# Value products of two attention units issued together, with four unit buffers and a 17-column value tile

## The edit

TensorE issues no value product in odd units; in each even unit n it issues those of units n-2 and n-1, one behind the other. `PR` has four unit buffers instead of three, and ScalarE's wait follows that. The value tile has 17 columns a head (16 values and the ones) instead of 32, so the product writes 17 rows of `OB` for each head, and `OB` is set to zero once ahead of the loop. The float32 buffer of the query and key projection, `qkf`, has three parts instead of four.

```diff
+PR_UNITS = 4
...
-        qkf = sb("qkf", [P, 4, HALF])
+        qkf = sb("qkf", [P, 3, HALF])
...
-        VS = sb("VS", [P, 2, NT, 32, 4])
-        PR = sb("PR", [P, 3, 4, HALF])
+        VS = sb("VS", [P, 2, NT, DH + 1, 4])
+        PR = sb("PR", [P, PR_UNITS, 4, HALF])
...
                 for x in range(4):
-                    mm = nc.tensor.matmul(OB[32 * x:32 * x + 32, t0 - HALF * h:t0 - HALF * h + w],
-                                          VS[:, q % 2, j, :, x], PR[:, n % 3, x, 0:w], start=(j == 0), stop=end)
+                    mm = nc.tensor.matmul(OB[32 * x:32 * x + DH + 1, t0 - HALF * h:t0 - HALF * h + w],
+                                          VS[:, q % 2, j, :, x], PR[:, n % PR_UNITS, x, 0:w], start=(j == 0), stop=end)
                 mm.then_inc(s_pv, 1)
...
-                        elif kind == "values":
-                            if n:
-                                values(b, n - 1)
-                            elif not start:
-                                values(b - 1, UB - 1)
+                        elif kind == "values" and n % 2 == 0:
+                            for m in (n - 2, n - 1):
+                                if n:
+                                    values(b, m)
+                                elif not start:
+                                    values(b - 1, UB + m)
...
             def after():
+                values(B - 1, UB - 2)
                 values(B - 1, UB - 1)
...
-                if part == 0 and not (isinstance(b, int) and b == 0 and n < 3):
-                    act.wait_ge(s_pv, UB * b + (n - 2))
+                if part == 0 and not (isinstance(b, int) and b == 0 and n < PR_UNITS):
+                    act.wait_ge(s_pv, UB * b + (n - PR_UNITS + 1))
...
-                    nc.scalar.activation(PR[:, n % 3, h0:h0 + nh, 0:w], src, ACT.Exp).then_inc(s_exp, 1)
+                    nc.scalar.activation(PR[:, n % PR_UNITS, h0:h0 + nh, 0:w], src, ACT.Exp).then_inc(s_exp, 1)
...
-                    if not (isinstance(b, int) and b == 0 and k < 4):
-                        act.wait_ge(s_split, 8 * b + (k - 3))
+                    if not (isinstance(b, int) and b == 0 and k < 3):
+                        act.wait_ge(s_split, 8 * b + (k - 2))
...
-                nc.vector.memset(VS[:, :, :, DH:32, :], 1.0)
+                nc.vector.memset(VS[:, :, :, DH:DH + 1, :], 1.0)
+                nc.vector.memset(OB[:, :], 0.0)
```

More of the change, by code:

```diff
@@ L808, in piece @@
                     scale = DH ** -0.5 if o < 2 else 1.0
-                    nc.scalar.activation(qkf[:, k % 4, :], SH[:, :], ACT.Identity, bias=qk_bias[:, o:o + 1], scale=scale)
+                    nc.scalar.activation(qkf[:, k % 3, :], SH[:, :], ACT.Identity, bias=qk_bias[:, o:o + 1], scale=scale)
                     nc.scalar.activation(parts[:, k // 2 % 2, 0, HALF * half:HALF * half + HALF], SH[:, :], ACT.Identity,
@@ L814, in piece @@
                     half = k % 2
-                    nc.scalar.activation(parts[:, k // 2 % 2, 1, HALF * half:HALF * half + HALF], qkf[:, k % 4, :], ACT.Copy)\
+                    nc.scalar.activation(parts[:, k // 2 % 2, 1, HALF * half:HALF * half + HALF], qkf[:, k % 3, :], ACT.Copy)\
                         .then_inc(s_mid, 1)
@@ L886, in mask @@
                 alone.wait_ge(s_exp, GROUPS_B * b + (GROUPS_Q * q + GROUP_OF[u] + len(unit_groups(h, j))))
-                block_ = PR[:, n % 3, :, 0:P]
+                block_ = PR[:, n % PR_UNITS, :, 0:P]
                 nc.gpsimd.affine_select(out=block_, in_=block_, compare_op=ALU.is_ge, fill=0.0, base=0,
@@ L893, in rest @@
                 read(alone, "qk", b, k)
-                f = qkf[:, k % 4, :]
+                f = qkf[:, k % 3, :]
                 t = slice(HALF * (k % 2), HALF * (k % 2) + HALF)
@@ L901, in last_part @@
                 t = slice(HALF * (k % 2), HALF * (k % 2) + HALF)
-                nc.gpsimd.tensor_tensor(parts[:, k // 2 % 2, 2, t], qkf[:, k % 4, :], parts[:, k // 2 % 2, 1, t], ALU.subtract)\
+                nc.gpsimd.tensor_tensor(parts[:, k // 2 % 2, 2, t], qkf[:, k % 3, :], parts[:, k // 2 % 2, 1, t], ALU.subtract)\
                     .then_inc(s_split, 1)
```

## The computation

```python
scores = jnp.einsum('bhtd,bhsd->bhts', q, k) * scale
scores = jnp.where(causal, -jnp.inf, scores)
attn = jax.nn.softmax(scores, axis=-1)
seq_out = jnp.einsum('bhts,bhsd->bhtd', attn, v)
...
x = x + _L0_attn_ref(_layernorm(x, axis=-1), ...)
x = x + _L0_ffn_ref(_layernorm(x, axis=-1), ...)
```

## Baseline

| | before |
|---|---|
| median of 3 runs, us | 4370.88 (4367.06 to 4371.99) |
| profiled execution, time in us | 4376.43 |
| profiled execution, span in us | 4374.7 |
| TensorE (PE) busy over the span, us | 3552.3 (81%) |
| VectorE (DVE) busy, us | 2874.6 (66%) |
| ScalarE (ACT) busy, us | 1911.4 (44%) |
| GpSimd (POOL) busy, us | 1932.9 (44%) |
| value products (L623), matmuls and their mean | 6144, 531 ns |
| in 1000 to 1240 us: PE / DVE / ACT / POOL busy, us | 217.28 / 168.85 / 123.56 / 109.16 |
| in 1000 to 1240 us: granted TensorE clock | 0.96 |

### Its profile

How to read it: one execution, slowest core, us unless ns; L and a number is a source line. 1 busy time by engine, 2 the same in 40 slices (tenths; PEclk the granted TensorE clock), 3 DMA queues, 4 the chain that set the end, 5 groups by cost and what they waited for, 6 DMA issues and landing times. The chain is left out here.

```text
span 4374.7 us, 75816 instructions
## 1 busy us (share of the span) xinstructions
PE 3552.3 (81%) x20578; PEld 1801.5 (41%) x20578; DVE 2874.6 (66%) x5580; ACT 1911.4 (44%) x3907; POOL 1932.9 (44%) x2024
## 2 busy tenths in 40 slices
PE   4689989899989898998989898989898987314555
PEld 2244444444444444444444444444444443103343
DVE  2567677776767676767676767676767674486443
ACT  2064546454545454555555555545454544001111
POOL 5144535444444445353536262626262621006776
PEclk8699999999999999999999999999999998557667
DMA  3415252626152525252535352535252521203333
GB/s 78 62 42 107 72 105 67 110 64 110 59 112 51 117 59 116 61 107 69 105 72 102 74 102 74 102 74 100 70 107 62 112 69 37 79 24 100 114 109 89
DMA packets 262616, 365.91 MB, mean 84 GB/s; under 512 B 93627, under 2 KB 195627, under 8 KB 249808
## 3 DMA queue, kind: packets, MB, share of 16 engines
q1 hardware_dynamic: 245840, 321.95, 34.4%
q0 software_dynamic: 16384, 39.09, 3.1%
HBM read 219.04 MB, written 151.58 MB: 85 GB/s over the span
## 5 line engine op out<-in xcount | busy, mean ns | idle before, releaser
L1065 DVE TENSOR_REDUCE mx<-MX 128x1 f32<-128x512 f32 (+3 forms) x2432 | 1529.7, 656 | 619.9 <-PE MX L639 382.2
L772 ACT ACTIVATE PR<-ES 128x512 f32<-128x512 f32 (+2 forms) x2688 | 1336.5, 539 | 1192.2 <-PE ES L605 1184.6
L636 PE MATMUL MX<-KS,QS 96*128 96x512 bf16 (+3 forms) x3072 | 980.8, 344 | 214.3 <-DVE mx L1065 208.5
L605 PE MATMUL ES<-QS,KS 99*128 99x512 bf16 (+3 forms) x3072 | 963.1, 340 | 76.3 <-issue 59.1
L888 POOL TENSOR_SCALAR_AFFINE_SELECT PR<-PR 128x512 f32<-128x512 f32 x512 | 343.6, 671 | 1352.7 <-ACT PR L772 1349.3
L623 PE MATMUL OB<-PR,VS 128*32 128x512 f32 (+3 forms) x6144 | 703.5, 531 | 36.4 <-POOL PR L888 36.3
L636 PEld LDWEIGHTS MX<-KS,QS 96*128 96x128 bf16 x3072 | 303.2, 100 | 820.9 <-DVE mx L1065 579.9
L605 PEld LDWEIGHTS ES<-QS,KS 99*128 99x128 bf16 x3072 | 294.0, 100 | 332.2 <-issue 134.5
L639 PE MATMUL MX<-causal,ident 128*128 128x128 bf16 x2048 | 411.2, 226 | 0.0
L1395 ACT ACTIVATE gotT<-TP 128x256 f32<-128x256 f32 x128 | 49.1, 383 | 571.4 <-PE TP L1366 568.7
L623 PEld LDWEIGHTS OB<-PR,VS 128*32 128x32 f32 x6144 | 166.8, 147 | 271.1 <-issue 208.8
(11 more groups left out here) (150 smaller groups left out, 4787.4 us busy)
## 6 DMA issues: line engine op xcount, KB each, us to landing
parts_d<-parts SPq DMA_DIRECT2D x64, 768.0 KB, 5.1
QS<-parts_d SPq DMA_DIRECT2D x384, 128.0 KB, 7.7
KS<-parts_d SPq DMA_DIRECT2D x384, 128.0 KB, 8.4
vmem<-vrow SPq DMA_DIRECT2D x128, 256.0 KB, 2.1
xh<-in_x SPq DMA_DIRECT2D x16, 1024.0 KB, 6.9
VS<-vmem SPq DMA_DIRECT2D x64, 256.0 KB, 3.3
xr<-in_x SPq DMA_DIRECT2D x32, 512.0 KB, 4.1
gh<-vmem SPq DMA_DIRECT2D x32, 512.0 KB, 5.1
```

What stands on the lines that cost most here:

```text
L605: mm = nc.tensor.matmul(ES[:, g % 3, w * x:w * x + w], KS[0:AROWS, q, h0 + x, P * j:P * j + P], QS[0:AROWS, q, h0 + x, t0:t0 + w], start=T ...
L636: mm = nc.tensor.matmul(MX[:, c % 2, w * x:w * x + w], QS[0:SROWS, q, h0 + x, P * i:P * i + P], KS[0:SROWS, q, h0 + x, s0:s0 + w], start=T ...
L772: nc.scalar.activation(PR[:, n % 3, h0:h0 + nh, 0:w], src, ACT.Exp).then_inc(s_exp, 1)
L1065: nc.vector.tensor_reduce(mx[:, h0:h0 + nh, i, s0 // HALF], MX[:, c % 2, 0:nh * w].rearrange("p (a b) -> p a b", b=w), AX, ALU.max)\
```

## Expected

TensorE was taken to bound the attention part: 84 us saved by pairs, some 25 us given back to uneven units, small terms besides, net some 65 us. Forecast 4305 us, range 4250 to 4365, faster 0.80.

## Measured

Slower: a run takes 3.5% more time than it did.

The changed kernel takes 4523.41 us (median of 4 runs, 4512.83 to 4526.66) against 4369.78 before: a ratio of 1.0348, with a 95% interval of 1.0329 to 1.0366. It is 154 us slower.

The account below looks back on a forecast made before the run.

Parts of the forecast that it names:

- TensorE bounds the attention part: Attention, 1000 to 1240 us: TensorE busy 217 us, VectorE 169, ScalarE 124, so TensorE time removed should mostly count.
- The uneven units give back some 25 us over the span: Odd units shorten, even ones lengthen, VectorE's reductions stay the same; TensorE's idle time for them grows by some 25 us.
- A pair saves 0.22 us: Value products: the second of a pair skips the way in and much of the way out; 84 us over 384 pairs.
- 17 columns instead of 32 add next to nothing: Value products' weight loads: 17 columns add next to nothing, since the moving columns set the product's length.
- The wait for the mask shrinks: TensorE's 37 us wait for the mask shrinks a little, as the older unit's product runs ahead of the younger's.
- ScalarE loses nothing by the four buffers: Exponentials: four buffers let ScalarE run as far ahead as before, so it should lose nothing.
- The strongest way to the other side: Projection buffer: ScalarE waits for GpSimd's last subtraction, 128 pieces by 0.8 us or so, ending at 4405 us; slower overall 0.12.

## Review

### Why the prediction was wrong

The prediction said 4305 us, 65 less than before; the kernel took 4523, 154 more. The runs take the kernel apart in three steps: the narrower value tile and the buffers, without the pairing, took 16 us off (4354.75 us; this is the unpaired kernel below); the pairing put 138 on (4492.41 us with TensorE's loop at its old place in the program); and the loop's new place put 31 on (4523.41 us).

**The main cause is the pairing: it left every odd unit without a value product, and TensorE then reached VectorE's maxima too early.** These are the maxima that VectorE takes of the chunks of scores, before TensorE may fill their buffer again. The wait for them rose from 13.5 to 21.2 us a sequence by the pairing alone, 119 us over the span, and 6.3 of these 7.8 us a sequence lie behind the scores of odd units, where the product is missing. With VectorE's maxima cut to a quarter of their columns the cost of pairing fell from 138 to 40 us, and in those 40 the same wait was still 8.3 against 4.5 us a sequence. The granted clock fell behind long waits. After a wait of 2.40 us TensorE worked 3.3 us at the granted clock 0.50, where the unpaired kernel, after 1.47 us at the same spot, kept 1.00. In all there were 24.5 us a sequence at the half clock, against 16.0. The part of the clock in the 138 us was not measured by itself. An estimate is 60 us, by which the busy time of TensorE's products other than the value products rose, with their number unchanged; the value products' own fell by 55.

Point by point:

- *TensorE bounds the attention part, as it is busy for 217 of 240 us, so time taken out there mostly counts.* This premise failed, and with it the next step. TensorE's busy time did fall, by 47 us, and the kernel became 154 us slower. The share of busy time is a mean. At the chunks TensorE waits for VectorE within the unit, and there a value product is cover: taking it away brings the wait forward by about the same time (2.40 us of wait instead of 1.47 at one spot, where the product had covered 1.00), and the even unit that has it twice gives nothing back: the waits there rose from 9.1 to 10.6 us a sequence.
- *The uneven units give back some 25 us over the span.* This is the step of the sum that failed, and it turned the sum around. The direction was right and the size was not: TensorE's wait for the maxima rose by 130 us over the span (208.5 to 338.9), more than the 84 us that the pairs were to save. The lower clock behind these waits had no term at all.
- *A pair saves 0.22 us.* Right. Two products of 512 columns hold TensorE for 1.86 us, two single ones of the same width for 2.00, and one way in of 0.09 us falls away, together 0.23. That the value products' busy time fell by 83 us, close to the 84 forecast for the pairs, is luck: 22 us came with the narrower tile, and the way in isn't busy time. The Trainium skill, "TensorEngine Tiling (Array Packing)", Key Properties, says that a change of tiling mode drains TensorE; the trace agrees in that a score product is followed by the next after 0.22 us but by a value product after 0.31. With a chunk put between the two products the kernel was 62 us slower, 0.16 us a pair.
- *17 columns instead of 32 add next to nothing.* Nearly: a single product of 512 columns takes 1.00 us, not 1.03, which over 768 products is at most 23 us; without the pairing their busy time fell by 22 us, and the kernel was 16 us faster.
- *The wait for the mask shrinks, as the older unit's product runs ahead.* It shrank, 2.31 to 1.36 us a sequence, but by luck: without the pairing it was 1.08, so the order of the products isn't the reason.
- *ScalarE loses nothing by the four buffers.* TensorE's wait for the exponentials did rise, from 0.78 to 1.85 us a sequence; it is 2.21 without the pairing, so it comes from the other parts and is small.
- *The strongest way to the other side, ScalarE held up by three parts of the projection buffer, 4405 us.* It didn't happen: the kernel that keeps the three parts and drops the pairing took 4355 us. The kernel became slower for another reason.
- *Not in the prediction: the turn of the loop,* where TensorE jumps back to the start of its loop over the sequences. Its idle time there rose from 4.5 to 9.3 us. Some 3 us of this is the place of the loop in TensorE's program, which had moved by the 16 entries of the product that the first sequence no longer issues; the rest came with the pairing. With those entries put back the kernel gained 31 us, and the kernel before, moved to the equivalent place, lost 33.

### What to carry to other kernels

Work that an in-order engine does between two waits is cover. Before moving it, look at which wait stands behind it in each unit, not at the engine's busy share: here 0.23 us saved a pair, 5.5 us a sequence, cost 7.8 us of waits a sequence and more time at the half clock. A gain from merging must be compared with the loss of evenness, and a wait that grows can lower TensorE's clock for what follows. And in a long unrolled loop, compare the idle time at its turn and the count of instruction loads in both pages: 16 entries ahead of the loop were worth 0.7% of the time.

### What the runs showed of the hardware

- **Where a loop starts in the program costs time.** TensorE's loop of 2925 entries doesn't stay loaded: a sequence makes 13 loads of 16 KB when the turn idles for 4.5 us. With the loop 16 entries earlier the paired kernel's program made 216 loads instead of 203, and a turn was 3.1 us longer; 240 entries later, the same place in a block of 256, the kernel before made 217 loads and a turn was 2.9 us longer. In the trace's DMA records one load starts within the idle time of each of the 13 turns of the kernel before and of the paired kernel with its loop at the old place, and two, some 3 us apart, in each turn of the changed kernel and of the kernel before with its loop moved. That the loop then starts in the last entries of a block, so that two loads are needed in turn, fits all of this but is argued, as no run located the block's edge. The Trainium skill, "Advanced Engine Details and Errata", ISA Cache, gives a line of 16 KB, or 256 instructions; the size agrees with the trace's loads (3.33 MB in 203).
- **A value tile of 17 instead of 32 columns shortens a product of 512 columns** from 1.03 to 1.00 us. The mean of one of its weight loads fell from 147 to 115 ns in the changed kernel, and to 117 without the pairing.
- **The clock can fall behind waits of a few microseconds.** After a wait of 2.4 us at one spot the granted clock was 0.50 in the 3 us that followed, in 12 of 12 sequences of the paired kernel with its loop at the old place and in 10 of 12 of the changed kernel; after 1.5 us at the same spot it stayed at 1.00 in 12 of 12 of the unpaired one.
